# Edge stage of a four-layer graph network: short source products placed between the f32 products on TensorE

## The chip, the cores and the metric

The kernel runs on one core of a Trainium2 chip. The metric is device time in microseconds (us) of one execution; before the change the median of three runs is 4127.61 us (4126.77 to 4129.7).

## The reference, cut to what matters

Four graph layers follow each other, each with a residual and a layer norm, on 6250 nodes with 64 features and 200000 edges sorted by `dst`. The change lies in the fourth, which works edge by edge:

```
pair_emb = concatenate([node_emb[src], node_emb[dst]], axis=-1)
h = relu(pair_emb @ W1 + b1)
interaction = h @ W2 + b2
gate = sigmoid(interaction @ Wg + bg)
gated = interaction * gate
summed = segment_sum(gated, src, num_segments=N)
counts = segment_sum(ones, src, num_segments=N)
return summed / maximum(counts, 1)[:, None]
```

The kernel multiplies the node features by the two halves of `W1` ahead of the edges: table A holds the part of a source node, table B (`b_table`, in device memory) that of a destination node. An edge then needs a row of A, plus a row of B, a relu, one product with `[W2, W2 Wg]` and a sum over its source.

## The kernel before, in words

First come a sort of the edges, a dense adjacency built in device memory, and three layers of dense bf16 products against it. Behind them stands the **edge stage**, which the change touches.

Here the edges, sorted by source, are cut into 391 groups of 512 (four blocks of 128), and a group that reaches into another tile of 128 source nodes is worked once for each such tile. Such a piece of work is an **item**; there are 440 (`ITEMS`). Each item goes through these steps on TensorE:

- **Source products** (`edge_rows`, line 1784, written b here): a 0/1 matrix `OT` of the item's edges times the source tile of A, which lies as three bf16 parts in `AT`. Four blocks by three parts make twelve bf16 products of 64 columns. They end with `rows_ready`.
- **Turn** (`turn_rows`, line 1795, T): two f32 transpositions of `BT`, the sum of the A and B rows.
- **Interaction** (`interact`, line 1804, I): four f32 products of 128 columns against `w2cat`. The chip runs each f32 product as two passes, so the trace has eight.
- **Edge sum** (`sum_edges`, line 1816, S): four f32 products of 65 columns with the 0/1 matrix `OS`, eight passes in the trace.

VectorE builds `OT` (line 934) and `OS` (line 952), adds the gathered B rows (`add_b`, line 943, which ends with `b_added`), multiplies by the gate (line 960) and adds the sum to its tile (line 969). ScalarE makes the relu (`hidden`, line 1432), the sigmoid (`gate`, line 1441) and the copy into `AT` (`copy_part`, line 1423). GpSimd gathers the B rows with four indirect DMAs a group (line 1132) into a ring of eight groups, and writes a slot again when `b_added` says that its last item has been added. SyncE's queue loads the item's source numbers, four items deep, released by `ot_ready`.

Each engine runs its own loop over items, written out by hand four items to a round: eight items ahead of the loop, 432 in it (`Fori(2, ITEMS // 4)`), and the last steps behind it. In an iteration i TensorE does b of item i, T of i-1, I of i-2 and S of i-3, in this order:

```python
edge_rows(i, s, False)
turn_rows(i - 1, (s + 3) % 4, False)
interact(i - 2, s % 2, False)
sum_edges(i - 3, (s + 1) % 4, False)
```

Of the kernel before, what the change touches and what calls it, by code (L numbers as in the profile page):

```python
# [15 lines left out]
P = 128  # L16
NODES = 6250
EDGES = 200000
D = 64
# [69 lines left out]
G = 4  # L89
GROUPS = -(-EDGES // (P * G))  # L90
ITEMS = GROUPS + NT - 1
# [8 lines left out]
SPAN = 7 * RING  # L100
HALF_SPAN = SPAN // 2
assert GR % SPAN == 0

def group_banks(layer, g):
# [37 lines left out]
def build_gnn(nc, x_in, src_in, dst_in, w0, b0, u1, v1, w2l, b2l, w1, b1, w2, b2, wg, bg, out):  # L143
# [11 lines left out]
    with ExitStack() as ctx:  # L155
        def sb(name, shape, dt):
            return ctx.enter_context(nc.sbuf_tensor(name, shape, dt))

        def sem(name):
            return ctx.enter_context(nc.semaphore(name))  # L160
# [65 lines left out]
        rows = sb("rows", [P, NTP * 2 * P], BF16)  # L226
# [72 lines left out]
        def ring(count, size, dt):  # L299

            nonlocal at
            n = count * size * (2 if dt == F32 else 1)
            v = spare[:, at:at + n]
            at += n
            return (v.bitcast(F32) if dt == F32 else v).rearrange("p (s n) -> p s n", s=count)
# [3 lines left out]
        AT = ring(4, 3 * D, BF16)  # L309
        SROW = ring(4, G * P, BF16)  # L310
        OT = ring(2, G * P, BF16)
# [6 lines left out]
        ps = ctx.enter_context(nc.psum_tensor("ps", [P, 8, 512], F32))  # L318
# [93 lines left out]
        rows_ready = sem("rows_ready")  # L412
# [3 lines left out]
        g_ps_ready = sem("g_ps_ready")  # L416
        gate_ready = sem("gate_ready")
        gated_ready = sem("gated_ready")
        sum_ready = sem("sum_ready")
# [858 lines left out]
        def _(e):  # L1278
# [19 lines left out]
            for k, n in enumerate(turns):  # L1298
                s = plan[n]
# [23 lines left out]
            for g, (_, n, f) in enumerate(FILL_ORDER):  # L1323
                e.wait_ge(cols_turned, g + 1)
                w = min(512, NIP - 512 * f)
                e.activation((lo_col, rel_col)[n][:, 512 * f:512 * f + w], ps[:, g % 7, 0:w], ACT.Copy
                             ).then_inc(cols_copied, 1)
# [84 lines left out]
            for t in range(NTP):  # L1412
                if t % 8 == 0:
                    e.wait_ge(dve, mark[f"p_{t // 8}"])
                ins = e.activation(X[:, t, :], X[:, t, :], ACT.Copy, scale=stat[:, 0, t:t + 1])
# [10 lines left out]
            def hidden(i, u, first):  # L1426
                e.wait_ge(h_ps_ready, i + 1)
                if not first:
                    e.wait_ge(g_ps_ready, i - 1)
                pair = H[0:D, u, :].rearrange("p (a h n) -> p a h n", h=2, n=P)  # L1430
                for h in range(2):
                    ins = e.activation(pair[:, :, h, :],  # L1432
                                       ps[h * D:(h + 1) * D, u, 0:2 * P].rearrange("p (a n) -> p a n", n=P),
                                       ACT.Relu, bias=b1col[h * D:(h + 1) * D, 0:1])
                ins.then_inc(h_ready, 1)

            def gate(i, u, first):
                e.wait_ge(g_ps_ready, i + 1)
                if not first:
                    e.wait_ge(gated_ready, i - 1)  # L1440
                e.activation(SG[:, u, :, :], ps[:, 2 + u, :].rearrange("p (j f) -> p j f", j=G)[:, :, D:2 * D],  # L1441
                             ACT.Sigmoid).then_inc(gate_ready, 1)
# [2 lines left out]
            copy_part(0, 0, True)  # L1445
            copy_part(1, 1, True)
            for i in range(8):
                if i >= 1:
                    hidden(i - 1, (i - 1) % 2, i < 3)
                if i >= 2:  # L1450
                    gate(i - 2, i % 2, i < 4)
                copy_part(i + 2, (i + 2) % 4, i < 2)
            with e.Fori(2, ITEMS // 4) as rnd:
                for s in range(4):
                    i = 4 * rnd + s
                    hidden(i - 1, (s + 1) % 2, False)
                    gate(i - 2, s % 2, False)
                    copy_part(i + 2, (s + 2) % 4, False)
            hidden(ITEMS - 1, (ITEMS - 1) % 2, False)
            for i in (ITEMS - 2, ITEMS - 1):  # L1460
                gate(i, i % 2, False)
            e.wait_ge(dve, mark["sum_scale"])

# [21 lines left out]
        def _(e):  # L1485
# [32 lines left out]
            for k, n in enumerate(turns):  # L1518
# [7 lines left out]
                for m in range(COLS // P):  # L1526
                    if m == 0:
                        e.wait_ge(half_sorted, k + 1)
                    if m == COLS // P // 2:
                        e.wait_ge(sorted_step, stages[n])  # L1530
                    ins = e.transpose(turn_ps[:, m * P:(m + 1) * P], keys[plan[n]["src"]][:, m * P:(m + 1) * P],  # L1531
                                      ident[:])
# [4 lines left out]
            for m in range(COLS // P):  # L1537
                ins = e.transpose(turn_ps[:, m * P:(m + 1) * P], keys[last % 2][:, m * P:(m + 1) * P], ident[:])
                if m % 4 == 3:
                    ins.then_inc(s_turned, 1)  # L1540
            for m in range(16):
# [3 lines left out]
                         stop=(m == 15))  # L1545
                if m % G == G - 1:
                    ins = e.matmul(ps[0:1, 4, 64:64 + NT], ones_b[:],
                                   below[:, m, WPT:WINDOWS].rearrange("p (t v) -> p t v", v=WPT)[:, :, 0],
                                   start=(m == G - 1), stop=(m == 15))
            ins.then_inc(starts_summed, 1)  # L1550
            e.wait_ge(starts_copied, 1)
            for k in range(WB):
                n = min(P, WINDOWS - k * P)
                ins = e.matmul(ps[0:n, 4, k:k + 1], starts_row[:, k * P:k * P + n], ones[0:1, 0:1], start=True,
                               stop=True)
            ins.then_inc(below_used, 1)
            for k in range(WB):
                n = min(P, WINDOWS - k * P)
                e.wait_ge(past_made, k + 1)
                for b in range(NIB):  # L1560
                    ins = e.matmul(ps[:, 4, 128 + 3 * b:131 + 3 * b], past[0:n, k % 2, b * P:(b + 1) * P],
                                   sel[0:n, k, :], start=(k == 0 and b == 0), stop=(k == WB - 1),
                                   skip_group_check=True)
# [17 lines left out]
            for b in range(ITEM_BLOCKS):  # L1581
                ins = e.matmul(ps[:, 4, 112 + b:113 + b], item_cmp[:, b * P:(b + 1) * P], ones[0:NT, 0:1],
                               start=True, stop=True)
# [6 lines left out]
            for g, (part, n, f) in enumerate(FILL_ORDER):  # L1590
# [3 lines left out]
                for b in range(4 * f, min(4 * f + 4, NIB)):  # L1594
                    ins = e.transpose(ps[:, g % 7, (b - 4 * f) * P:(b - 4 * f + 1) * P], sources[n][:, b, :], ident[:])
# [7 lines left out]
            with e.Fori(0, NI // HOTS // 2) as r:  # L1603
                e.load(packed, pack_tab[0:1, bass.ds(r * (2 * HOTS // PACK), 2 * HOTS // PACK)])
                for k in range(2 * HOTS):
# [3 lines left out]
                    if k % 8 == 0:  # L1609
# [3 lines left out]
                             start=False, stop=False, skip_group_check=True).then_inc(item_done, 1)  # L1613
# [159 lines left out]
                pair_products(g, g % 4, 0)  # L1773

            def edge_rows(i, s, first):

                e.wait_ge(at_ready, i + 1)
                e.wait_ge(ot_ready, i + 1)
                if not first:  # L1780
                    e.wait_ge(b_added, i - 1)
                for j in range(G):
                    for k in range(3):
                        ins = e.matmul(ps[:, 6 + s % 2, j * D:(j + 1) * D], OT[:, s % 2, j * P:(j + 1) * P],  # L1784
                                       AT[:, s, k * D:(k + 1) * D], start=(k == 0), stop=(k == 2))
                ins.then_inc(rows_ready, 1)

            def turn_rows(i, s, first):

                e.wait_ge(b_added, i + 1)  # L1790
                if not first:
                    e.wait_ge(h_ready, i - 1)
                e.sem_inc(turn_passed, 1)
                for j in range(G // 2):
                    ins = e.transpose(ps[:, s % 2, j * P:(j + 1) * P], BT[:, s, j * P:(j + 1) * P], ident[:])  # L1795
                ins.then_inc(h_ps_ready, 1)

            def interact(i, u, first):

                e.wait_ge(h_ready, i + 1)  # L1800
                if not first:
                    e.wait_ge(gated_ready, i - 1)
                for j in range(G):
                    ins = e.matmul(ps[:, 2 + u, j * P:(j + 1) * P], H[0:D + 1, u, j * P:(j + 1) * P], w2cat[:],  # L1804
                                   start=True, stop=True)
                ins.then_inc(g_ps_ready, 1)

            def sum_edges(i, s, first):

                u = s % 2  # L1810
                e.wait_ge(gated_ready, i + 1)
                e.wait_ge(os_ready, i + 1)
                if not first:
                    e.wait_ge(sum_taken, i)
                for j in range(G):
                    ins = e.matmul(ps[:, 4 + u, 0:D + 1], OS[:, s, j, :], MG[:, u, j, :], start=(j == 0),  # L1816
                                   stop=(j == G - 1))
                ins.then_inc(sum_ready, 1)

            e.wait_ge(dve, mark["a_split"])  # L1820
            for i in range(8):
                edge_rows(i, i % 4, i < 2)
                if i >= 1:
                    turn_rows(i - 1, (i - 1) % 4, i < 3)
                if i >= 2:
                    interact(i - 2, i % 2, i < 4)
                if i >= 3:
                    sum_edges(i - 3, (i - 3) % 4, i < 5)
            with e.Fori(2, ITEMS // 4) as rnd:
                for s in range(4):  # L1830
                    i = 4 * rnd + s
                    edge_rows(i, s, False)
                    turn_rows(i - 1, (s + 3) % 4, False)
                    interact(i - 2, s % 2, False)
                    sum_edges(i - 3, (s + 1) % 4, False)
            turn_rows(ITEMS - 1, (ITEMS - 1) % 4, False)
            for i in (ITEMS - 2, ITEMS - 1):
                interact(i, i % 2, False)
                sum_edges(i - 1, (i - 1) % 4, False)
            sum_edges(ITEMS - 1, (ITEMS - 1) % 4, False)  # L1840

# [21 lines left out]
```

## Time and profile before

| | us |
|---|---|
| median of three runs | 4127.61 |
| the profiled execution's own time | 4122.44 |
| its span, first to last instruction | 4120.7 |
| TensorE busy in the span | 3631.3 (88%) |
| VectorE, ScalarE, GpSimd busy | 2352.7, 1768.7, 1568.8 |

```text
span 4120.7 us, 130776 instructions
## 1 busy us (share of the span) xinstructions
PE 3631.3 (88%) x40587; PEld 3180.0 (77%) x40588; DVE 2352.7 (57%) x7074; ACT 1768.7 (43%) x3946; POOL 1568.8 (38%) x1680
## 2 busy tenths in 40 slices
PE   6984378888887988999979999999999999999996
PEld 2442244444445987989979999999999999999996
DVE  9999899999996021021155544444444444444445
ACT  7974178888884000000033333333333333333334
POOL 1000100000000000000057777777777777777774
PEclk9996599999998999999965555555555555555555
DMA  1000012222225988889832222222222222222222
GB/s 46 4 3 1 21 79 109 109 103 99 109 109 225 361 283 306 314 315 330 266 85 55 56 57 56 55 56 55 55 56 55 56 55 56 56 56 54 55 56 41
DMA packets 182945, 444.91 MB, mean 108 GB/s; under 512 B 53003, under 2 KB 111635, under 8 KB 157039
## 3 DMA queue, kind: packets, MB, share of 16 engines
q1 hardware_dynamic: 131475, 387.96, 27.5%
q0 software_dynamic: 51040, 53.55, 6.3%
q8 instruction: 106, 1.74, 0.2%
q10 hardware_dynamic: 252, 1.08, 0.1%
q14 instruction: 72, 0.59, 0.0%
HBM read 356.29 MB, written 86.12 MB: 107 GB/s over the span
## 4 chain that ended last, share of the span: by engine, by line
PE 44%; DVE 16%; issue 13%; POOL 12%; DMA 7%; POOLq 3%; ACT 3%; DVEq 1%; ACTq 0%; SPq 0%; PEldq 0%
PE ps L1638 16%; POOL x L1132 11%; DVE x L572 9%; PE ps L1612 7%; PE ps L1804 7%; DMA x<-b_table,gidx 7%; PE ps L1816 7%; DVE rows L728 4%; POOLq L1123 3%; PE ps L1784 2%; PE ps L1795 2%; ACT stage L1347 1%; PE ps L1531 1%; ACT ps L1331 1%; DVEq L728 1%
## 5 line engine op out<-in xcount | busy, mean ns | idle before, releaser
L1132 POOL DMA_INDIRECT x<-b_table,gidx x1568 | 1487.8, 949 | 484.0 <-issue 419.5
L1804 PE MATMUL ps<-w2cat,x 65*128 65x128 f32 x3520 | 842.4, 421 | 0.0
L1804 PEld LDWEIGHTS ps<-w2cat,x 65*128 65x128 f32 x3520 | 805.1, 334 | 0.0
L1816 PEld LDWEIGHTS ps<-x 128*128 128x128 f32 x3520 | 803.5, 333 | 0.0
L1816 PE MATMUL ps<-x 128*128 128x65 f32 x3520 | 795.5, 405 | 0.0
L1612 PE MATMUL ps<-rows 128*128 128x448 bf16 x2272 | 614.6, 398 | 148.2 <-DVE rows L728 65.7
L1432 ACT ACTIVATE x<-ps,b1col 64x256 f32<-64x256 f32 x880 | 412.8, 469 | 739.2 <-PE ps L1795 733.6
L1612 PEld LDWEIGHTS ps<-rows 128*128 128x128 bf16 x2272 | 328.8, 145 | 434.0 <-issue 308.5
L943 DVE TENSOR_TENSOR x<-ps,x 128x256 f32<-128x256 f32 x440 | 186.8, 425 | 735.7 <-POOLq L1131 520.0
L728 DVE TENSOR_SCALAR rows<-iota_c,x 128x448 bf16<-128x448 bf16 x2272 | 578.9, 338 | 24.9 <-PE ps L1612 23.5
L1638 PE MATMUL ps<-x,rows 128*128 (+1 forms) x13230 | 410.6, 194 | 50.3 <-issue 32.4
L1638 PEld LDWEIGHTS ps<-x,rows 128*128 128x128 bf16 x13230 | 400.5, 98 | 60.6 <-issue 54.6
L1347 ACT ACTIVATE stage<-ps 128x448 bf16<-128x448 f32 x700 | 387.9, 558 | 116.9 <-PE ps L1612 106.2
L1784 PEld LDWEIGHTS ps<-x 128*128 128x128 bf16 x5280 | 392.5, 142 | 16.9 <-issue 16.8
L572 DVE TENSOR_TENSOR x<-x 128x512 f32<-128x512 f32 (+5 forms) x570 | 394.5, 751 | 16.8 <-ACT x L1308 11.4
L952 DVE TENSOR_SCALAR x<-iota_f,stage 128x128 f32<-128x128 f32 x1760 | 400.9, 311 | 3.2 <-PE ps L1816 3.2
L1331 ACT ACTIVATE ps<-zero_col 128x448 f32<-128x448 f32 x707 | 395.9, 570 | 0.0
L1784 PE MATMUL ps<-x 128*128 128x64 bf16 x5280 | 371.3, 242 | 16.6 <-ACT x L1423 16.6
L1441 ACT ACTIVATE x<-ps 128x256 f32<-128x256 f32 x440 | 168.6, 383 | 333.5 <-PE ps L1804 333.5
L1087 POOL DMA_INDIRECT T<-key_rows,item_group x4 | 3.8, 943 | 800.1 <-DVE x L773 799.2
L1795 PE MATMUL ps<-ident,x 128*128 128x128 f32 x880 | 293.1, 437 | 13.5 <-DVE x L943 12.4
L1099 POOL TENSOR_TENSOR X<-X,stat 128x512 f32<-128x512 f32 (+1 forms) x21 | 19.9, 949 | 726.1 <-DVE stat L784 726.1
(272 smaller groups left out, 3015.1 us busy)
## 6 DMA issues: line engine op xcount, KB each, us to landing
rows<-adjacency SPq DMA_DIRECT2D x90, 1024.0 KB, 5.3
adjacency<-stage SPq DMA_DIRECT2D x50, 1568.0 KB, 5.2
x<-adjacency SPq DMA_DIRECT2D x60, 1024.0 KB, 5.6
x<-src_rows SPq DMA_DIRECT2D x440, 128.0 KB
rows<-adjacency SPq DMA_DIRECT2D x90, 544.0 KB, 4.9
x<-adjacency SPq DMA_DIRECT2D x60, 544.0 KB, 5.3
x<-b_table,gidx POOLq DMA_INDIRECT x1568
key_rows<-x ACTq DMA_DIRECT2D x1, 1024.0 KB, 4.4
```

The source lines that it names most:

```text
L572: ins = e.tensor_tensor(view(b, high, down), view(a, 0, down), view(a, 1, down), op)
L728: ins = e.tensor_scalar(hot_dst[:, k, :], iota_c[:], rel_col[:, bass.ds(i0 + k, 1)], None, ALU.is_equal)
L952: ins = e.tensor_scalar(OS[:, s, j, :], iota_f[:], src_items[:, bass.ds(G * i + j, 1)], None, ALU.is_equal)
L1132: e.indirect_dma_start(out=BGT[:, s, j, :], out_offset=None, in_=b_table, in_offset=bass.IndirectOffsetOnAxis(ap=gidx[:, u * G + j:u * G + ...
L1331: e.activation(ps[:, bank, 0:WIN], repeat(zero_col[:], WIN), ACT.Copy).then_inc(evicted, 1)
L1347: e.activation(stage[:, h, v * WIN:(v + 1) * WIN], ps[:, v % RINGW, 0:WIN], ACT.Copy).then_inc(strip_out, 1)
L1432: ins = e.activation(pair[:, :, h, :], ps[h * D:(h + 1) * D, u, 0:2 * P].rearrange("p (a n) -> p a n", n=P), ACT.Relu, bias=b1col[h * D:(h ...
L1612: e.matmul(psf[:, bass.ds(at_bank, WIN)], hot_src[:, k // HOTS, :, k % HOTS], hot_dst[:, k % HOTS, :], start=False, stop=False, skip_group ...
L1638: ins = e.matmul(acc_ps[:, t, :], tile_rows[n][:, c:c + P], x3[:, bass.ds(r * SLOTS + ((layer + 1) % 2 * NTP + n), 1), k * D:(k + 1) * D]. ...
L1784: ins = e.matmul(ps[:, 6 + s % 2, j * D:(j + 1) * D], OT[:, s % 2, j * P:(j + 1) * P], AT[:, s, k * D:(k + 1) * D], start=(k == 0), stop=( ...
L1804: ins = e.matmul(ps[:, 2 + u, j * P:(j + 1) * P], H[0:D + 1, u, j * P:(j + 1) * P], w2cat[:], start=True, stop=True)
L1816: ins = e.matmul(ps[:, 4 + u, 0:D + 1], OS[:, s, j, :], MG[:, u, j, :], start=(j == 0), stop=(j == G - 1))
```

## The change

TensorE's iteration i now begins with T of item i-2, then waits for what b of item i needs, and runs I of item i-3 and S of item i-4 with the twelve products of b spread among them: `BESIDE` says which of the twelve follow which f32 product. Two follow each of the four products of I, two the first of S, one each the second and the third; none follows the last. The signal `rows_ready` comes with the twelfth, `g_ps_ready` and `sum_ready` with the last product of their own step as before. T, I and S so lie one item further back against b. ScalarE's loop follows (relu of i-2, gate of i-3); VectorE's, GpSimd's and SyncE's are as they were. The eight items ahead of the loop keep b in one piece, and behind the loop T, I and S of one more item follow.

```diff
+BESIDE = (0, 2, 4, 6, 8, 10, 11, 12)
...
             with e.Fori(2, ITEMS // 4) as rnd:
                 for s in range(4):
                     i = 4 * rnd + s
-                    hidden(i - 1, (s + 1) % 2, False)
-                    gate(i - 2, s % 2, False)
+                    hidden(i - 2, s % 2, False)
+                    gate(i - 3, (s + 1) % 2, False)
                     copy_part(i + 2, (s + 2) % 4, False)
...
+            def rows_products(s, n0, n1):
+                for n in range(n0, n1):
+                    j, k = divmod(n, 3)
+                    ins = e.matmul(ps[:, 6 + s % 2, j * D:(j + 1) * D], OT[:, s % 2, j * P:(j + 1) * P],
+                                   AT[:, s, k * D:(k + 1) * D], start=(k == 0), stop=(k == 2))
+                return ins
+
+            def wait_rows(i, first):
 
                 e.wait_ge(at_ready, i + 1)
                 e.wait_ge(ot_ready, i + 1)
                 if not first:
                     e.wait_ge(b_added, i - 1)
...
-            def interact(i, u, first):
+            def interact(i, u, first, beside=None):
...
                 for j in range(G):
                     ins = e.matmul(ps[:, 2 + u, j * P:(j + 1) * P], H[0:D + 1, u, j * P:(j + 1) * P], w2cat[:],
                                    start=True, stop=True)
-                ins.then_inc(g_ps_ready, 1)
+                    if j == G - 1:
+                        ins.then_inc(g_ps_ready, 1)
+                    if beside is not None:
+                        rows_products(beside, BESIDE[j], BESIDE[j + 1])
...
                 for j in range(G):
                     ins = e.matmul(ps[:, 4 + u, 0:D + 1], OS[:, s, j, :], MG[:, u, j, :], start=(j == 0),
                                    stop=(j == G - 1))
-                ins.then_inc(sum_ready, 1)
+                    if j == G - 1:
+                        ins.then_inc(sum_ready, 1)
+                    if beside is not None and j < G - 1:
+                        rows = rows_products(beside, BESIDE[G + j], BESIDE[G + j + 1])
+                        if j == G - 2:
+                            rows.then_inc(rows_ready, 1)
...
-                    edge_rows(i, s, False)
-                    turn_rows(i - 1, (s + 3) % 4, False)
-                    interact(i - 2, s % 2, False)
-                    sum_edges(i - 3, (s + 1) % 4, False)
-            turn_rows(ITEMS - 1, (ITEMS - 1) % 4, False)
-            for i in (ITEMS - 2, ITEMS - 1):
-                interact(i, i % 2, False)
-                sum_edges(i - 1, (i - 1) % 4, False)
+                    turn_rows(i - 2, (s + 2) % 4, False)
+                    wait_rows(i, False)
+                    interact(i - 3, (s + 1) % 2, False, beside=s)
+                    sum_edges(i - 4, s, False, beside=s)
+            for i in range(ITEMS, ITEMS + 2):
+                turn_rows(i - 2, (i - 2) % 4, False)
+                interact(i - 3, (i - 3) % 2, False)
+                sum_edges(i - 4, (i - 4) % 4, False)
+            interact(ITEMS - 1, (ITEMS - 1) % 2, False)
+            sum_edges(ITEMS - 2, (ITEMS - 2) % 4, False)
             sum_edges(ITEMS - 1, (ITEMS - 1) % 4, False)
```

How the products stand on TensorE in one iteration of the loop, before (an f32 product is one row here and two passes in the trace; the brackets name the semaphores waited for):

```order
L1784 MATMUL ps<-x 128x64 [waits b_added,ot_ready,at_ready]
L1784 MATMUL ps<-x 128x64 x11
L1795 MATMUL ps<-ident,x 128x128 [waits b_added,h_ready]
L1795 MATMUL ps<-ident,x 128x128
L1804 MATMUL ps<-w2cat,x 128x128 [waits gated_ready,h_ready]
L1804 MATMUL ps<-w2cat,x 128x128 x3
L1816 MATMUL ps<-x 128x65 [waits sum_taken,os_ready,gated_ready]
L1816 MATMUL ps<-x 128x65 x3
```

The same place in the changed kernel, where line 1783 is b, 1805 T, 1814 I and 1829 S; the loop's middle iteration from the second product of I to the end of S:

```order
L1814 MATMUL ps<-w2cat,x 128x128
L1783 MATMUL ps<-x 128x64 x2
L1814 MATMUL ps<-w2cat,x 128x128
L1783 MATMUL ps<-x 128x64 x2
L1829 MATMUL ps<-x 128x65 [waits sum_taken,os_ready,gated_ready]
L1783 MATMUL ps<-x 128x64 x2
L1829 MATMUL ps<-x 128x65
L1783 MATMUL ps<-x 128x64
L1829 MATMUL ps<-x 128x65
L1783 MATMUL ps<-x 128x64
L1829 MATMUL ps<-x 128x65
```

One block of twelve became seven pieces, each with an f32 product on either side. The start of the same iteration, with the waits that stood before b:

```order
L1805 MATMUL ps<-ident,x 128x128 [waits b_added,h_ready]
L1805 MATMUL ps<-ident,x 128x128
L1789 REGISTER_ALU
L1814 MATMUL ps<-w2cat,x 128x128 [waits h_ready,b_added,gated_ready,ot_ready,at_ready]
L1783 MATMUL ps<-x 128x64 x2
```

The waits of b moved to the first product of I, so that I now waits for `ot_ready` and `at_ready` as well; T comes first.

## Rows read from the trace of the kernel before

**Rows 1.** Windows: end of the third layer, the gap, the edge stage (TensorE).

```profile
core 0: us, PE busy (x), PEclk, DMA share, GB/s
2060.00:2090.00 30.00, 24.89 (x526) 1.00 0.30 111
2090.00:2100.00 10.00, 7.81 (x55) 0.83 0.81 185
2100.00:2120.00 20.00, 1.06 (x8) 0.60 0.16 40
2122.00:4058.00 1936.00, 1924.06 (x13001) 0.50 0.24 56
```

**Rows 2.** Timeline of TensorE's products over one item: start, length, line, count.

```profile
3002.06 0.84 PE L1784 MATMUL ps<-x 128*128 128x64 bf16 x12
3002.72 0.67 PE L1795 MATMUL ps<-ident,x 128*128 128x128 f32 x2
3003.17 1.92 PE L1804 MATMUL ps<-w2cat,x 65*128 65x128 f32 x8
3004.88 1.81 PE L1816 MATMUL ps<-x 128*128 128x65 f32 x8
3006.49 0.74 PE L1784 MATMUL ps<-x 128*128 128x64 bf16 x10
```

**Rows 3.** Timeline of the weight loads of the same item.

```profile
3001.85 0.89 PEld L1784 LDWEIGHTS ps<-x 128*128 128x128 bf16 x12
3002.66 0.32 PEld L1795 LDWEIGHTS ps<-ident,x 128*128 128x128 f32 x2
3002.96 1.83 PEld L1804 LDWEIGHTS ps<-w2cat,x 65*128 65x128 f32 x8
3004.67 1.83 PEld L1816 LDWEIGHTS ps<-x 128*128 128x128 f32 x8
```

**Rows 4.** Lines 1784 and 1816 alone, 2200 to 4050 us: durations (min/median/max).

```profile
L1784 PEld LDWEIGHTS ps<-x x4968: 130/130/253, 2200.6 to 4048.0; 128*128 128x128 bf16 x199
L1784 PE MATMUL ps<-x x4968: 241/241/258, 2200.8 to 4048.0; 128*128 128x64 bf16 x199
...
L1816 PE MATMUL ps<-x x3309: 315/417/418, 2199.7 to 4047.2; 128*128 128x65 f32 x195
L1816 PEld LDWEIGHTS ps<-x x3308: 332/333/334, 2199.8 to 4047.1; 128*128 128x128 f32 x195
```

**Rows 5.** Line 1795 over the whole span: count, first and last start.

```profile
L1795 PE MATMUL ps<-ident,x x880: 417/422/455, 2121.6 to 4080.3; 128*128 128x128 f32 x176
```

**Rows 6.** Line 1132 over the whole span, then GpSimd's timeline: one gather to the next.

```profile
L1132 POOL DMA_INDIRECT x<-b_table,gidx x1568: 938/944/1079, 2100.8 to 4075.3; - x196
...
3001.30 0.94 POOL L1132 DMA_INDIRECT x<-b_table,gidx  x1 [0.30 <-issue]
3002.55 0.94 POOL L1132 DMA_INDIRECT x<-b_table,gidx  x1 [0.30 <-issue]
3003.80 0.94 POOL L1132 DMA_INDIRECT x<-b_table,gidx  x1 [0.30 <-issue]
3005.05 0.94 POOL L1132 DMA_INDIRECT x<-b_table,gidx  x1 [0.30 <-DMA x<-b_table,gidx]
```

**Rows 7.** Timeline of VectorE over one item.

```profile
3002.43 0.22 DVE L969 TENSOR_TENSOR stage<-stage,ps 128x65 f32 x1 [0.89 <-PE ps L1816]
3002.58 0.96 DVE L952 TENSOR_SCALAR x<-iota_f,stage 128x128 f32<-128x128 f32 x4
3005.07 0.42 DVE L943 TENSOR_TENSOR x<-ps,x 128x256 f32<-128x256 f32 x1 [1.52 <-POOLq L1131]
3005.41 0.34 DVE L934 TENSOR_SCALAR x<-x,part_f 128x512 bf16<-128x512 bf16 x1
```

**Rows 8.** Timeline of TensorE ahead of the edge stage.

```profile
2090.64 7.23 PE L1719 MATMUL ps<-wb,x 128*128 128x128 f32 x50 [2.68 <-issue]
2099.42 1.16 PE L1719 MATMUL ps<-wb,x 128*128 128x128 f32 x8 [1.55 <-DVE T L921]
2102.98 0.49 PE L1719 MATMUL ps<-wb,x 128*128 128x128 f32 x2 [2.40 <-DVE T L921]
2120.09 1.44 PE L1784 MATMUL ps<-x 128*128 128x64 bf16 x24 [16.62 <-ACT x L1423]
```

More of the change, by code:

```diff
@@ L1447, in _ @@
             for i in range(8):
-                if i >= 1:
-                    hidden(i - 1, (i - 1) % 2, i < 3)
                 if i >= 2:
-                    gate(i - 2, i % 2, i < 4)
+                    hidden(i - 2, i % 2, i < 4)
+                if i >= 3:
+                    gate(i - 3, (i - 3) % 2, i < 5)
                 copy_part(i + 2, (i + 2) % 4, i < 2)
@@ L1455, in _ @@
                     i = 4 * rnd + s
-                    hidden(i - 1, (s + 1) % 2, False)
-                    gate(i - 2, s % 2, False)
+                    hidden(i - 2, s % 2, False)
+                    gate(i - 3, (s + 1) % 2, False)
                     copy_part(i + 2, (s + 2) % 4, False)
-            hidden(ITEMS - 1, (ITEMS - 1) % 2, False)
-            for i in (ITEMS - 2, ITEMS - 1):
+            for i in range(ITEMS - 3, ITEMS):
+                if i < ITEMS - 1:
+                    hidden(i + 1, (i + 1) % 2, False)
                 gate(i, i % 2, False)
@@ L1773, in _ @@
                 pair_products(g, g % 4, 0)
-            def edge_rows(i, s, first):
+            def rows_products(s, n0, n1):
[5 more added lines that the diff above has]
+            def wait_rows(i, first):
                 e.wait_ge(at_ready, i + 1)
@@ L1781, in edge_rows @@
                     e.wait_ge(b_added, i - 1)
[L1782 to L1786, printed above, removed]
+            def edge_rows(i, s, first):
+                wait_rows(i, first)
+                rows_products(s, 0, 3 * G).then_inc(rows_ready, 1)
             def turn_rows(i, s, first):
@@ L1805, in interact, with sum_edges @@
                                    start=True, stop=True)
-                ins.then_inc(g_ps_ready, 1)
-            def sum_edges(i, s, first):
+                    if j == G - 1:
+                        ins.then_inc(g_ps_ready, 1)
+                    if beside is not None:
+                        rows_products(beside, BESIDE[j], BESIDE[j + 1])
+            def sum_edges(i, s, first, beside=None):
                 u = s % 2
@@ L1822, in _ @@
                 edge_rows(i, i % 4, i < 2)
-                if i >= 1:
-                    turn_rows(i - 1, (i - 1) % 4, i < 3)
                 if i >= 2:
-                    interact(i - 2, i % 2, i < 4)
+                    turn_rows(i - 2, (i - 2) % 4, i < 4)
                 if i >= 3:
-                    sum_edges(i - 3, (i - 3) % 4, i < 5)
+                    interact(i - 3, (i - 3) % 2, i < 5)
+                if i >= 4:
+                    sum_edges(i - 4, (i - 4) % 4, i < 6)
             with e.Fori(2, ITEMS // 4) as rnd:
@@ L1831, in _ @@
                     i = 4 * rnd + s
-                    edge_rows(i, s, False)
-                    turn_rows(i - 1, (s + 3) % 4, False)
-                    interact(i - 2, s % 2, False)
-                    sum_edges(i - 3, (s + 1) % 4, False)
-            turn_rows(ITEMS - 1, (ITEMS - 1) % 4, False)
-            for i in (ITEMS - 2, ITEMS - 1):
-                interact(i, i % 2, False)
-                sum_edges(i - 1, (i - 1) % 4, False)
+                    turn_rows(i - 2, (s + 2) % 4, False)
[8 more added lines that the diff above has]
+            sum_edges(ITEMS - 2, (ITEMS - 2) % 4, False)
             sum_edges(ITEMS - 1, (ITEMS - 1) % 4, False)
```

## The prediction

> **What bounds the kernel now.** I read the windows first, to see which engine fills the edge stage and at which clock; then the timeline of one item on TensorE and, beside it, that of its weight loads; then GpSimd's gathers, since TensorE waits for them through VectorE's addition; last VectorE's own order, for what the moved signal meets.
>
> The windows [rows 1] show TensorE busy 1924 of 1936 us in the edge stage, with a granted clock of 0.50, the lower level of 1.2 GHz, all through it. So the stage's time is TensorE's time for an item, times the items. The timeline [rows 2] gives that item: it begins at 3002.06 with b, and the next b begins at 3006.49, 4.43 us later. Within it b takes 0.66 us for twelve products, T 0.45 for two, I 1.71 for eight passes (0.2135 each), S 1.61 for eight.
>
> Two things in these rows decide the change. First, **how far loads run ahead**. T's first load starts at 3002.66, when the twelfth product of b starts (3002.06 + 11 x 0.055); I's first load at 3002.96, when the second transposition starts; S's first at 3004.67, when the last pass of I starts (3003.17 + 7 x 0.2135 = 3004.66) [rows 2, 3]. A product's weights are loaded while the one product ahead of it runs, never while the one before that does. From one product's start to the next is therefore the longer of two times: the columns of the first, or the weight load of the second. Second, **S is set by its loads, I by both**. S moves 65 columns where I moves 128, yet each of its passes takes as long as one of I: its own columns need 0.2135 x 65 / 128 = 0.108 us, and the f32 load needs the 0.2135. The durations say the same [rows 4]: the first pass of S, whose weights came in under I, took 315 ns, the others 417, so they stood about 0.1 us inside the array. S adds up: 7 x 0.2135 + 0.108 = 1.60, where the row has 1.61. A short product has 0.053 us of columns, and its bf16 load hides under that; the first behind an f32 product took 258 ns where 241 is the median [rows 4], 0.017 more, so two of them need 0.070.
>
> The second engine is close behind. A gather takes 1.25 us from start to start [rows 6], four to a group, and 1568 of them lie between 2100.8 and 4075.3: 1974.5 us where 1567 x 1.25 is 1959. GpSimd so has 16 us to spare in the whole stage. TensorE loses a little to it: 440 turns lie between 2121.6 and 4080.1 (880 rows, two an item, the last at 4080.3) [rows 5], 1958.5 / 439 = 4.461 us an item where an undisturbed one takes 4.43 or a little less. That is some 0.034 x 432 = 15 us of waits in the loop.
>
> **The change part by part.** It removes and adds no product, no load and no DMA; it changes each product's neighbours, 432 times.
>
> - *I.* Each f32 product is two passes: pass to pass 0.2135; pass to the first short product 0.2135 (the pass's columns, the short load under them); short to short 0.070; short to the next f32 pass the longer of 0.053 and 0.2135, that is 0.2135, since the f32 load can only start when the last short product does. Together 0.7105, four times: 2.842 us.
> - *S.* The first product: 0.2135 + 0.108 + 0.070 + 0.2135 = 0.605. The second and third, with one short product each: 0.2135 + 0.108 + 0.2135 = 0.535, twice 1.070. The fourth: 0.2135 + 0.108 = 0.3215, then T, whose load fits under the 0.108. Together 1.997 us.
> - *T.* Two at 0.2135: 0.427 us (the 0.02 that T lost to its load behind b goes: 0.45 less 2 x 0.2135).
>
> The item then takes 2.842 + 1.997 + 0.427 = 5.266 us. By the same numbers it took 0.66 + 0.45 + 1.71 + 1.60 = 4.42 before, so it grows by **0.84 us**. The short products do run while f32 weights could have been loaded, but each of the seven pieces turns one load that overlapped 0.108 or 0.2135 us of f32 columns into one that overlaps 0.053. Times 432: 363 us. All of it lies on the path, since TensorE is never idle for long. Against it stand the 15 us of waits for gathers, which go: at 5.27 us an item GpSimd's 4 x 1.25 = 5.0 us a group is no longer late even where every item needs a new group. The gathers, the SyncE queue's loads and their DMAs are the same in number and are released once an item as before; GpSimd is then the one that waits, for its ring slot.
>
> *The moved waits.* `rows_ready` now comes 0.32 us before S ends, in place of the iteration's start. Then VectorE adds the last sum, builds `OS`, adds B and builds `OT`: 3002.43 to 3005.75 [rows 7], 3.3 us of which 1.5 are a wait for GpSimd. T of that item comes a whole item later, after 5.27 us, so about 2 us are left over. If that cover were gone, T would wait, with I, S and the next b behind it. I take this at nothing. Behind the loop one more T, I and S stand, and one fewer ahead: nothing.
>
> Sum against the profiled execution: 4122.4 + 363 - 15 = 4470. It ran 5.2 us below the median of the runs, so the forecast is **4475 us**.
>
> *The one unknown price* is the step from a short product to a two-pass f32 load, which the edge stage never had; its nearest row is T behind b. From below: if the load could start one short product sooner, 0.160 in place of 0.2135, seven times, 0.374 us an item less: 162 us, so 4313. From above: the longest step in this item is that between the two turns, 0.24 (0.45 less 0.2135); seven times 0.03 more make 91 us, so 4566. I take 0.2135 because three loads in rows 3 start exactly with the product just ahead of them.
>
> The rule that speaks against this is in the Trainium skill, "TensorE: Matmul & The Clock Gate", section "Step-by-step: what each phase is for": the engine pulls weight loads ahead of products in flight, out of a deep queue, where they go to a background weight buffer. The rows agree for one product ahead, and not for more. If loads could go further ahead, the first rival below would hold.
>
> **The rivals.**
>
> 1. *Loads run freely ahead, and the short products fill the holes of S.* Then only the sums count: loads of 16 x 0.2135 + 2 x 0.1 + 12 x 0.053 = 4.25 us an item (0.053 is the most a short load can take, since it hides under a short product; T's load took that and the 0.02 by which it held T back, some 0.1 at most), more than the columns. That is below what GpSimd allows, 4 x 1.25 x 392 / 440 = 4.45 an item (1568 gathers are 392 groups), so the gathers would set the stage: 16 us less, 4107, by the runs 4112: faster by 0.4%. It decides from the point where a load may start while two products are outstanding. For it: S does leave the array 0.1 us of 0.2135 unused [rows 4]. Against: rows 3, where no load does so. **0.07**.
> 2. *The clock rises.* Fifty f32 products in a row ran from 2090.64 while the granted clock was 0.83 on average, so it was at its upper level for most of them [rows 1, 8]; it was lower again after the pauses of 1.55, 2.40 and 16.62 us. In the edge stage it never rose. With 2.4 GHz an item would take 2.6 us, and the gathers would bound: 16 us less, and half of the 9 us that T, I and S take behind the last b: about 4107 by the runs. Against: the same columns move in a longer item, so I see nothing in the change that would raise it. **0.04**.
> 3. *A wait takes the place.* If VectorE's chain of 3.3 us stood open by a third, each item would lose 1.1 us more: 475 us, some 4950. Against: the 2 us of room above. **0.04**.
> 4. *Part of the f32 load hides after all*, more than my lower bound but less than rival 1: 4112 to 4310, most of it slower. **0.03**.
>
> My forecast has **0.82**. That the change would do nothing can be left out: the order of the products shows the seven pieces.
>
> **How the numbers follow.** The forecast's own range, 4310 to 4570, is that of the one unknown price, and holds nearly all of its 0.82; rivals 1 to 4 lie outside, about 2 in 10. What a measurement of this kernel can tell from no change is about 0.2%, 8 us. Faster by more: rivals 1 and 2, 0.11. Slower by more: the forecast, rival 3 and most of rival 4, 0.88. Between: 0.01.
>
> **What would show it.** In the changed profile the granted clock of the edge stage stays 0.50. A piece of two short products and the f32 product before it take 0.71 us in I and 0.605 in the first of S; the first pass of I or S behind a short product starts its load with that product. An item takes 5.27 us. TensorE stays busy, its waits for VectorE's addition go, and GpSimd now waits for `b_added`. I am wrong if an item takes 4.5 us or less, if the clock leaves 0.50, or if TensorE shows idle time ahead of T.

## The result and the profile after

The changed kernel takes 4433.73 us (median of 8 runs, 4429.54 to 4443.65) against 4127.19 us before (8 runs): a ratio of 1.0743, 95% interval 1.0731 to 1.0755, so 307 us slower. The forecast was 4475 us within 4310 to 4570. The profiled execution took 4437.44 us, its span is 4435.7 us, 315 us over that of before.

The windows of the changed kernel, the stretch ahead of the edge stage and the stage itself (columns as in [rows 1], with all engines):

```profile
core 0: us, PE busy (x) PEld busy (x) DVE busy (x) ACT busy (x) POOL busy (x), PEclk, DMA share, GB/s
2100.00:2130.00 30.00, 8.99 (x60) 8.45 (x60) 27.09 (x57) 15.26 (x53) 15.91 (x18) 0.68 0.39 89
2130.00:4395.00 2265.00, 2262.00 (x13158) 2151.87 (x13159) 955.31 (x3512) 742.17 (x1759) 1475.63 (x1566) 0.50 0.21 48
```

TensorE is busy throughout, the granted clock is 0.50 (1.2 GHz) as before, and the stage is longer. The line of the turns gives the time of an item (line 1805, the same view as [rows 5]), and the line of the gathers the waits of GpSimd (line 1135, as the first of [rows 6]):

```profile
L1805 PE MATMUL ps<-ident,x x880: 417/417/455, 2132.5 to 4395.3; 128*128 128x128 f32 x176
```

```profile
L1135 POOL DMA_INDIRECT x<-b_table,gidx x1568: 938/944/1426, 2110.0 to 4350.4; - x196
its engine sat idle before it (us, times) until:
  issue: 438.3, 1319
  DVE x L946: 270.9, 113
```

The last turn starts at 4395.3, the first of its item 0.2 us earlier, and the first item's at 2132.5: 2262.6 / 439 = 5.15 us an item over the whole stage, where it was 4.46. GpSimd, which before waited 4.6 us for VectorE's addition in the whole stage, now waits 271 us for it: TensorE alone now sets the pace.

One item on TensorE, its weight loads in order of time (as [rows 3]; line 1814 is I, 1783 b, 1829 S, 1805 T):

```profile
3002.32 0.44 PEld L1805 LDWEIGHTS ps<-ident,x 128*128 128x128 f32 x2
3002.75 0.55 PEld L1814 LDWEIGHTS ps<-w2cat,x 65*128 65x128 f32 x2
3003.17 0.36 PEld L1783 LDWEIGHTS ps<-x 128*128 128x128 bf16 x2
3003.46 0.53 PEld L1814 LDWEIGHTS ps<-w2cat,x 65*128 65x128 f32 x2
3003.86 0.36 PEld L1783 LDWEIGHTS ps<-x 128*128 128x128 bf16 x2
3004.15 0.53 PEld L1814 LDWEIGHTS ps<-w2cat,x 65*128 65x128 f32 x2
3004.56 0.36 PEld L1783 LDWEIGHTS ps<-x 128*128 128x128 bf16 x2
3004.84 0.53 PEld L1814 LDWEIGHTS ps<-w2cat,x 65*128 65x128 f32 x2
3005.25 0.36 PEld L1783 LDWEIGHTS ps<-x 128*128 128x128 bf16 x2
3005.54 0.53 PEld L1829 LDWEIGHTS ps<-x 128*128 128x128 f32 x2
3005.84 0.36 PEld L1783 LDWEIGHTS ps<-x 128*128 128x128 bf16 x2
3006.12 0.53 PEld L1829 LDWEIGHTS ps<-x 128*128 128x128 f32 x2
3006.43 0.25 PEld L1783 LDWEIGHTS ps<-x 128*128 128x128 bf16 x1
3006.64 0.55 PEld L1829 LDWEIGHTS ps<-x 128*128 128x128 f32 x2
3006.96 0.25 PEld L1783 LDWEIGHTS ps<-x 128*128 128x128 bf16 x1
3007.17 0.55 PEld L1829 LDWEIGHTS ps<-x 128*128 128x128 f32 x2
3007.49 0.44 PEld L1805 LDWEIGHTS ps<-ident,x 128*128 128x128 f32 x2
```

An item runs from 3002.32 to 3007.49, 5.17 us; 0.74 more than the 4.43 of [rows 2]. Read the starts of line 1783: a piece with its f32 product repeats after 3004.56 - 3003.86 = 0.70 us in I, after 3006.43 - 3005.84 = 0.59 with two short products in S, and after 3006.96 - 3006.43 = 0.53 with one. The twelve short products, which stood in one block, now stand in seven pieces, and behind each an f32 load begins late, which leaves a hole in the work. How late is best seen at the last two pieces, which hold one short product each. These are their rows among the products:

```profile
3006.64 0.26 PE L1783 MATMUL ps<-x 128*128 128x64 bf16 x1
3007.17 0.26 PE L1783 MATMUL ps<-x 128*128 128x64 bf16 x1
```

The f32 loads behind them (line 1829, above) start at 3006.64 and 3007.17 too. Each begins with the short product just ahead of it and not while the longer pass before that runs. (A load's row is longer than the 0.213 us from one f32 load to the next, as the rows of consecutive loads overlap: 333 ns in [rows 4]. The time that an f32 load takes is here that from its start to the start of the next.)

### The profile page after: what moved, and what is told of

Read it like the earlier page. It is cut to its first block, busy times and chain, and to the rows that moved or that the text cites. A ratio compares the mean times of both kernels' runs of the same rounds, so it can differ in the third digit from the quotient of the medians.

```text
span 4435.7 us, 130884 instructions
## 1 busy us (share of the span) xinstructions
PE 3953.9 (89%) x40587; PEld 3395.5 (77%) x40588; DVE 2356.1 (53%) x7074; ACT 1770.7 (40%) x3946; POOL 1567.7 (35%) x1680
## 4 chain that ended last, share of the span: by engine, by line
PE 76%; DVE 15%; issue 5%; ACT 2%; DVEq 1%; DMA 1%; POOL 0%; SPq 0%; ACTq 0%; PEldq 0%; POOLq 0%
PE ps L1814 22%; PE ps L1829 19%; PE ps L1642 15%; DVE x L575 8%; PE ps L1616 8%; PE ps L1783 6%; DVE rows L731 4%; PE ps L1805 4%; PE ps L1535 1%; ACT stage L1350 1%; DVEq L731 1%; POOL x L1082 0%; ACT ps L1334 0%; PE ps L1703 0%; DVE rows L725 0%
## 5 line engine op out<-in xcount | busy, mean ns | idle before, releaser
L1814 PE MATMUL ps<-w2cat,x 65*128 65x128 f32 x3520 | 1186.2, 472 | 0.0
L1829 PE MATMUL ps<-x 128*128 128x65 f32 x3520 | 1017.6, 435 | 0.0
L1783 PEld LDWEIGHTS ps<-x 128*128 128x128 bf16 x5280 | 898.8, 175 | 127.6 <-issue 18.1
L1814 PEld LDWEIGHTS ps<-w2cat,x 65*128 65x128 f32 x3520 | 937.2, 327 | 0.0
L1829 PEld LDWEIGHTS ps<-x 128*128 128x128 f32 x3520 | 932.9, 329 | 0.0
L1783 PE MATMUL ps<-x 128*128 128x64 bf16 x5280 | 905.2, 252 | 17.4 <-ACT x L1426 16.7
L972 DVE TENSOR_TENSOR stage<-stage,ps 128x65 f32 x440 | 98.1, 223 | 649.6 <-PE ps L1829 649.4
L1642 PE MATMUL ps<-x 128*128 (+1 forms) x8820 | 275.1, 194 | 21.5 <-issue 20.9
```

What stands on the lines that cost most here:

```text
L1642: ins = e.matmul(acc_ps[:, t, :], tile_rows[n][:, c:c + P], x3[:, bass.ds(r * SLOTS + ((layer + 1) % 2 * NTP + n), 1), k * D:(k + 1) * D]. ...
```

## The experiments

The theory is that the weights of a product are loaded while the one product ahead of it runs. A short product covers 0.053 us of the 0.213 us that an f32 load takes, where a pass of I covers all of it and a pass of S 0.107. So a piece put into I costs 0.213 - 0.053 = 0.160 us an item, a piece put into S 0.107 - 0.053 = 0.053, whatever is in the piece. There are three rivals: the shift by one item and the moved waits cost the time, each change between bf16 and f32 has a fixed price, or GpSimd has a larger part.

**1. The shift alone.** The order in the loop of the changed kernel, with b in one piece:

```diff
-                    turn_rows(i - 2, (s + 2) % 4, False)
-                    wait_rows(i, False)
-                    interact(i - 3, (s + 1) % 2, False, beside=s)
-                    sum_edges(i - 4, s, False, beside=s)
+                    edge_rows(i, s, False)
+                    turn_rows(i - 2, (s + 2) % 4, False)
+                    interact(i - 3, (s + 1) % 2, False)
+                    sum_edges(i - 4, s, False)
```

> The changed kernel with the twelve short products back in one piece ahead of the turn; turn, interaction and edge sum stay one item further back. Theory (a piece costs what the f32 load behind it overlaps less): no f32 load stands behind a short product except the turn's, so an item takes 4.43 us as before and the time is 4110 to 4130. Rival (the shift by one item, or the moved waits, cost the time): about 4434, as the change.

Measured: 4131.58 us, ratio 1.0012 (1.0003 to 1.0021). The shift and ScalarE's new order cost about 5 us of the 307 (1 to 9 by the interval), so the rival falls. The time lies 1.6 us above the expected range, since the waits did not get shorter: 440 turns from 2128.8 to 4092.7 are 4.47 us an item, against 4.46 before. Between 2200 and 4050 us TensorE is idle for 15.7 us, where it was 11.5 before, and nearly all of that now lies ahead of b (line 1783), until VectorE has built `OT`. VectorE builds it right behind its addition of the gathered rows [rows 7], so a late gather may well hold TensorE there too; why these waits are 4 us longer was not tried.

**2. to 4. The same twelve products in other places.** Only the places in `BESIDE` differ from the changed kernel, and `rows_ready` comes with the twelfth product wherever that stands.

```diff
-BESIDE = (0, 2, 4, 6, 8, 10, 11, 12)
+BESIDE = (0, 0, 0, 0, 0, 4, 8, 12)
```

> The changed kernel with the short products in three pieces of four, all in the edge sum (behind its first, second and third product). Theory: a piece there costs 0.213 + 0.106 + 0.070 + 2 x 0.053 + 0.197 = 0.692 where the two passes and four short products took 0.427 + 0.213 = 0.640: 0.05 each; an item takes 4.54 us, the time is about 4160. Rival (each of the pieces has the same price, 0.746 / 7 = 0.107 us, wherever it lies): an item of 4.75, 4250.

Measured: 4153.74 us, ratio 1.0062 (1.0047 to 1.0078).

```diff
-BESIDE = (0, 2, 4, 6, 8, 10, 11, 12)
+BESIDE = (0, 3, 6, 9, 12, 12, 12, 12)
```

> The changed kernel with the short products in four pieces of three, all in the interaction (behind each of its four products). Theory: a piece there costs 2 x 0.213 + 0.073 + 0.053 + 0.197 = 0.749 where the two passes and three short products took 0.427 + 0.160 = 0.587: 0.16 each; an item takes 5.03 us, the time is about 4370. Rival (same price for each piece, 0.107): an item of 4.85, 4295.

Measured: 4362.17 us, ratio 1.0572 (1.0555 to 1.0588).

```diff
-BESIDE = (0, 2, 4, 6, 8, 10, 11, 12)
+BESIDE = (0, 0, 0, 0, 12, 12, 12, 12)
```

> The changed kernel with the short products in one piece of twelve behind the last product of the interaction, ahead of the edge sum. Theory: one f32 load (0.197) lies behind a short product, and the turn no longer stands behind one: an item takes 4.54 us, the time is about 4160. Rival (same price for each piece, 0.107 for the one): an item of 4.53, about the same, so this run speaks to the sign alone; if order among f32 and bf16 cost nothing, 4127.

Measured: 4156.25 us, ratio 1.0076 (1.006 to 1.0091).

All three lie within 8 us of the theory, and the first two 96 and 67 us from the fixed price. The item can be read from one place in the weight loads of each kernel to the same place an item later. First the kernel with three pieces in S (line 1830 is S), from the third product's load to the next item's:

```profile
3000.38 0.53 PEld L1830 LDWEIGHTS ps<-x 128*128 128x128 f32 x2
...
3004.91 0.53 PEld L1830 LDWEIGHTS ps<-x 128*128 128x128 f32 x2
```

That is 4.53 us. With four pieces in I (line 1783 is b), from the third piece to the next item's third:

```profile
3000.76 0.42 PEld L1783 LDWEIGHTS ps<-x 128*128 128x128 bf16 x3
3001.10 0.53 PEld L1815 LDWEIGHTS ps<-w2cat,x 65*128 65x128 f32 x2
...
3005.03 0.42 PEld L1783 LDWEIGHTS ps<-x 128*128 128x128 bf16 x3
3005.36 0.53 PEld L1815 LDWEIGHTS ps<-w2cat,x 65*128 65x128 f32 x2
3005.77 0.36 PEld L1783 LDWEIGHTS ps<-x 128*128 128x128 bf16 x2
```

That is 5.01 us, and 0.74 to 0.75 from one piece to the next. (The window cuts the last row.) With one piece between I and S:

```profile
3000.73 0.89 PEld L1783 LDWEIGHTS ps<-x 128*128 128x128 bf16 x12
...
3005.27 0.84 PEld L1783 LDWEIGHTS ps<-x 128*128 128x128 bf16 x11
```

That is 4.54 us. The rest of each stage agrees: from one turn's load to the next, the items between 2200 and 4050 us take 4.533, 5.013 and 4.533 us in the median, and none is more than 1 ns off. Three pieces in S cost as much as one behind I: 3 x 0.053 = 0.16. From all three the bare item, with no f32 load behind a short product, comes out alike: 4.53 - 0.16, 5.01 - 4 x 0.16 and 4.54 - 0.16 are 4.37 or 4.38 us; the kernel before, whose b stands ahead of T's shorter load, pays 0.05 over that. The changed kernel is then 4.37 + 4 x 0.16 + 3 x 0.053 = 5.17, as its timeline has it.

**5. All twelve in one piece inside S.**

```diff
-BESIDE = (0, 2, 4, 6, 8, 10, 11, 12)
+BESIDE = (0, 0, 0, 0, 0, 12, 12, 12)
```

> The changed kernel with all twelve short products in one piece behind the first product of the edge sum. Theory: a piece costs by the place of it, 0.053 us in the edge sum whatever number of short products is in it, over a bare item of 4.373 us: an item takes 4.427 us as before, with waits for gathers again, and the time is 4120 to 4135. Rival (a piece has a price of its own, the 0.16 of the piece between interaction and edge sum): an item of 4.53, about 4155.

Measured: 4126.56 us, ratio 1.0002 (0.9992 to 1.0011), as before. In its weight loads the piece recurs after 3004.29 - 2999.86 = 4.43 us:

```profile
2999.86 0.89 PEld L1783 LDWEIGHTS ps<-x 128*128 128x128 bf16 x12
3000.68 1.38 PEld L1830 LDWEIGHTS ps<-x 128*128 128x128 f32 x6
...
3004.29 0.89 PEld L1783 LDWEIGHTS ps<-x 128*128 128x128 bf16 x12
```

The same twelve products behind the last product of I cost 0.11 us an item more than behind the first of S, one f32 product later. Moving the waits of b into I so costs nothing here either, since this kernel has them there too.

**6. A longer short product.** This is the last test of why. The four pieces in I stay where they are, but in each one product of 192 columns takes the place of three of 64 with the same weights, so that more columns stand ahead of the f32 load.

```diff
+            def wide_product(s, j):
+                ins = e.matmul(ps[:, 6 + s % 2, j * D:(j + 3) * D], OT[:, s % 2, j * P:(j + 1) * P],
+                               AT[:, s, 0:3 * D], start=True, stop=True)
+                if j == G - 1:
+                    ins.then_inc(rows_ready, 1)
...
-                        rows_products(beside, BESIDE[j], BESIDE[j + 1])
+                        wide_product(beside, j)
```

> The kernel with four pieces in the interaction, but each piece is one bf16 product of 192 columns in place of three of 64; the three parts of a row of A are no longer summed and later blocks write over part of the earlier ones, so the A rows are left incomplete. Theory: the f32 load behind a piece overlaps the columns of its last product, now 0.160 of 0.213 us, so a piece costs 0.053 in place of 0.16: an item takes 4.59 us, the time is about 4180. Rival (a fixed price for each change from bf16 to f32): an item of 5.01, about 4362 as the kernel with three short ones.

Measured: 4174.88 us, ratio 1.0122 (1.0105 to 1.0139), 187 us under the kernel with three short products in each of the same four places. The sum of columns is the same, and so is the number of changes between bf16 and f32. There are eight products fewer an item; but experiment 5 has all twelve and costs nothing, so it is not their number that costs the time. The weight loads (line 1789 is b, 1821 I, 1812 T):

```profile
3001.10 0.44 PEld L1812 LDWEIGHTS ps<-ident,x 128*128 128x128 f32 x2
3001.53 0.55 PEld L1821 LDWEIGHTS ps<-w2cat,x 65*128 65x128 f32 x2
3001.96 0.15 PEld L1789 LDWEIGHTS ps<-x 128*128 128x128 bf16 x1
3002.17 0.55 PEld L1821 LDWEIGHTS ps<-w2cat,x 65*128 65x128 f32 x2
3002.59 0.15 PEld L1789 LDWEIGHTS ps<-x 128*128 128x128 bf16 x1
...
3005.69 0.44 PEld L1812 LDWEIGHTS ps<-ident,x 128*128 128x128 f32 x2
```

A piece with its f32 product repeats after 0.63 to 0.64 us (three passes' worth, 3 x 0.213) where it took 0.74 to 0.75 with three products of 64, and the item takes 4.59. So the hole is what the product ahead of the load does not cover, and no price of the change of type.

**7. The gathers, on the kernel before.**

```diff
-                for j in range(G):
+                for j in range(1, G):
                     if j == G - 1 and (not first or s >= GLAG):
-                        e.wait_ge(b_landed[(s - GLAG) % RING], 16 * G * (rnd + (s >= GLAG)))
+                        e.wait_ge(b_landed[(s - GLAG) % RING], 16 * (G - 1) * (rnd + (s >= GLAG)))
...
+            e.memset(BGT[:, :, 0, :], 0.0).then_inc(blanked, 1)
```

> The kernel before with three of the four gathers of each group; the B rows of the first block are left out (zeros). Theory: GpSimd then takes 3.75 us a group and TensorE no longer waits for it; each item takes 4.427 us and the 15 us of waits go: 4110 to 4114. Rival (the longer items come from VectorE or from elsewhere): the time stays at 4123 or more, with items over 4.5 us left in the timeline. It also shows what the best order of the products could have brought at the most under four gathers.

Measured: 4110.03 us, ratio 0.9964 (0.995 to 0.9978). The line of its turns, and under it what TensorE's idle time ahead of them came from:

```profile
L1798 PE MATMUL ps<-ident,x x880: 417/422/455, 2128.0 to 4068.2; 128*128 128x128 f32 x176
its engine sat idle before it (us, times) until:
  issue: 2.4, 3
  DVE x L944: 1.9, 2
```

The last item's first turn starts 0.2 us ahead of the last row, so (4068.0 - 2128.0) / 439 = 4.42 us an item, where before had 4.46, and the idle time ahead of the turns that VectorE's addition ended went from 12.4 us in 25 waits to 1.9 in 2. So the 15 us were the gathers': when they are not late, the kernel before runs at the pace of its own products and loads.

## Why the forecast held, and where it was off

- **Loads run one product ahead.** Shown. Placing the same products differently moves the item by 0.16 us a piece in I and 0.053 in S (experiments 2 to 5), and more columns ahead of the load shrink the hole (6). Had loads gone past two products, the kernel with three pieces in S would have been no slower than before, and it is slower by 0.6%. The Trainium skill, "TensorE: Matmul & The Clock Gate", section "Step-by-step: what each phase is for", says that weight loads are pulled ahead of products in flight. The traces here agree for the one product just ahead, with which the loads at 3006.64 and 3007.17 start.
- **The size of a step, the term that missed.** The forecast counted 0.070 us from the first to the second short product behind an f32 product, 0.017 of it for the first one's longer time, and a full 0.2135 for the load behind them. The step in I measures 0.70 by the rows (0.693 as the mean of three steps, 3003.17 to 3005.25), not 0.7105; that of the first of S measures 0.59, not 0.605; those with one short product measure 0.53, as forecast (0.535). The load gains back what the pair lost. In the trace each f32 load behind a pair lasts 316 to 318 ns, and one behind a single short product 332 or 333, which is the median; the line of I in the changed kernel has the two figures (min/median/max):

```profile
L1814 PEld LDWEIGHTS ps<-w2cat,x x3520: 316/333/338, 2134.5 to 4400.2; 65*128 65x128 f32 x196
```

  Five pairs of 0.017 are 0.085 us an item, 37 us in 432, which is nearly all of the 41 us between 4475 and 4434. A rounding goes the other way: the forecast's own terms, 5.266 less 4.42, make 0.846 us an item, not 0.84, which would have put it 3 us higher still. Why the load behind a pair is shorter was not tried.
- **The waits for gathers.** Forecast 15 us given back; experiment 7 removed 16 from the kernel before, and in the changed kernel TensorE no longer waits for VectorE's addition, save once (2.1 us), while GpSimd waits for it.
- **The moved waits at nothing.** This came as forecast: between 2200 and 4050 us TensorE is never idle in the changed kernel, and experiment 5, which has the same moved waits, costs nothing.
- **The clock.** It is 0.50 in the edge stage of the changed kernel, as forecast. The rival that it rises was not met: every kernel run has 0.50 from 2200 to 4050 us.
- **The profiled execution** is 315 us longer by its span where the medians differ by 307: its edge stage began 10.9 us later (2132.5 against 2121.6), which no part of the change touches; the runs of either kernel spread by over 10 us.

## What to carry to other kernels

Before spreading short products among long ones, look at what each weight load overlaps: here the time from one product's start to the next is the longer of the columns of the product ahead and the load of the one behind. A short product hides little of a long load (0.053 of 0.213 us here), so keep the short ones together and put the end of their block in front of the shortest load there is, as the kernel before does with the turn (its loads last 216 ns in the median, those of I 333), or put the block behind a product that does not cover its successor's load anyway, as experiment 5 does. And ask first which engine comes next: here the gathers left 16 us [rows 6], 0.4%, to be won at the most, where the change lost 7%.

## What the runs showed that was not expected

The number of short products in a piece does not matter to what the piece costs: pieces of one, two, three, four and twelve fit one price by place, to within the 0.01 us of the rows. And the 17 ns that the first bf16 product behind an f32 one takes longer are no cost where a second one follows, since the next f32 load is shorter by the same (316 ns against 333).
